# Reordering the gate search, the last norm and the expert products at the end of a two-block convolution and mixture kernel

### What is the reference?

```python
def _ln_t(v, eps=1e-05):
    m = jnp.mean(v, axis=-1, keepdims=True)
    s = jnp.var(v, axis=-1, keepdims=True)
    return (v - m) / jnp.sqrt(s + eps)

def _moe(tokens, router_w, w1, b1, w2, b2):      # tokens = _ln_t(t), 2048 x 64
    logits = tokens @ router_w.T                 # 8 experts
    probs = softmax(logits)
    rw, re = top_k(probs, 2)                     # ties go to the lower expert
    rw = rw / rw.sum(-1, keepdims=True)
    combine = zeros(N, 8).at[arange(N)[:, None], re].set(rw)
    out = tokens
    for e in range(8):
        h = gelu(tokens @ w1[e] + b1[e], approximate=False)
        out = out + combine[:, e:e + 1] * (h @ w2[e] + b2[e])
    return out
# the block gives t + _moe(...)
```

### Which lines change?

VectorE's chain for chunk 0 (search of the best two, gates, parts) now begins before the norm's refinement, and the operations of the refinement stand between its steps. The wide copy of the root, made by VectorE before, is made by ScalarE from the root of each token. The weights of chunk 0 come from exp(-d) and a reciprocal, in place of the hyperbolic tangent. The transposed weights of chunk 0 leave PSUM by VectorE, those of chunk 1 by ScalarE. The search of chunk 1 is split around the first two pairs. On TensorE the router's product for chunk 0 comes first, there are six `keep_clock` products in place of ten, and the order of the expert products and their PSUM banks differ.

```diff
-        MOE_CB, MOE_Y = [(0, 7), (3, 4)], [5, 6]
-        MOE_Z = [(1, 2), (3, 4)] * 2 + [(1, 2)] * 4
+        MOE_CB, MOE_Y = [(0, 7)] * 7 + [(1, 2)], [5, 6]
+        MOE_Z = [(1, 2), (3, 4)] * 4
...
-        TANH_UNITS, GATES_OUT_UNITS = [-1, 9], [5, 13]
+        WIDE_UNIT, TANH_UNIT, GATES_OUT_UNIT = 1, 5, 9
...
-            for t in range(NT):
-                ln_square(3, t)
-                ln_copy_out(3, t)
-                ln_inverse_root(3, t)
+            first_half = slice(0, NTOK // NT)
+
+            def ln_widen(t):
+                act.wait_ge(root_ready, t + 1)
+                act.activation(rstd_wide[:, t], token_rstd[:, 2 * JC * t:2 * JC * (t + 1)].unsqueeze(2)
+                               .to_broadcast([128, 2 * JC, C]), ACT.Copy).then_inc(ln_rstd, 1)
+
+            ln_square(3, 0)
+            ln_copy_out(3, 0)
+            ln_inverse_root(3, 0)
+            ln_square(3, 1)
+            ln_copy_out(3, 1)
+            act.wait_ge(top_ready, 1)
+            act.activation(top[:, 3, first_half], top[:, 2, first_half], ACT.Exp, scale=-1.0).then_inc(weight_exp, 1)
+            ln_widen(0)
+            ln_inverse_root(3, 1)
             act.preload_act_table_set("gelu_and_others")
...
-            tanh_of_tops(0)
...
             for u in range(NU):
                 gelu(u)
-                if u in GATES_OUT_UNITS:
-                    gates_out(GATES_OUT_UNITS.index(u))
-                if u == TANH_UNITS[1]:
+                if u == WIDE_UNIT:
+                    ln_widen(1)
+                if u == TANH_UNIT:
                     tanh_of_tops(1)
+                if u == GATES_OUT_UNIT:
+                    gates_out(1)
...
-            def gates(t):
-
-                dve.wait_ge(tanh_ready, t + 1)
-                signal(dve.tensor_scalar(top_of(4, t), top_of(3, t), 0.5, 0.5, ALU.mult, ALU.add))
-                step(dve.tensor_scalar(top_of(5, t), top_of(3, t), -0.5, 0.5, ALU.mult, ALU.add))
-                signal(dve.tensor_tensor(tok(comb, t), tok(mask1, t), every(4, t), ALU.mult))
-                step(dve.tensor_tensor(tok(comb2, t), tok(mask2, t), every(5, t), ALU.mult))
-                step(dve.tensor_tensor(tok(lg2, t), tok(comb, t), tok(comb2, t), ALU.add))
-
-            def gate_thirds(t):
...
+            def variance_eps(t):
+                dve.wait_ge(ln_log, 2 * 3 + t + 1)
+                signal(dve.tensor_scalar(var[:, t], ln_bank(3, t, 1)[:, 0:2 * JC], EPS[LN_EPS_COLUMN[3]], None,
+                                         ALU.add))
+
+            def newton_product(t):
+                dve.wait_ge(ln_root, 2 * 3 + t + 1)
+                signal(dve.tensor_tensor(g[t], var[:, t], root[:, t], ALU.mult))
+
+            def newton_rest(t):
+                signal(dve.scalar_tensor_tensor(r[t], g[t], -0.5, root[:, t], ALU.mult, ALU.mult))
+
+            def finished_root(t):
+                dve.scalar_tensor_tensor(tok2(token_rstd, t), r[t], 1.5, root[:, t],
+                                         ALU.add, ALU.mult).then_inc(root_ready, 1)
+
+            def search_and_gates():
+
+                dve.wait_ge(router_done, 1)
+                step(best(0))
+                step(equal_best(0))
+                step(best_keys(0))
+                step(best_key(0))
+                step(best_mask(0))
+                step(others(0))
+                variance_eps(0)
+                step(second_best(0))
+                newton_product(0)
+                step(best_difference(0))
+                newton_rest(0)
+                step(second_equal(0))
+                finished_root(0)
+                step(second_keys(0))
+                scaled_difference(0)
+                step(second_key(0))
+                step(second_mask(0))
+
+                dve.wait_ge(weight_exp, 1)
+                step(dve.tensor_scalar(top_of(5, 0), top_of(3, 0), 1.0, None, ALU.add))
+                step(dve.reciprocal(top_of(4, 0), top_of(5, 0)))
+                signal(dve.tensor_tensor(tok(comb, 0), tok(mask1, 0), every(4, 0), ALU.mult))
+                step(dve.tensor_tensor(top_of(5, 0), top_of(3, 0), top_of(4, 0), ALU.mult))
+                step(dve.tensor_tensor(tok(comb2, 0), tok(mask2, 0), every(5, 0), ALU.mult))
+                step(dve.tensor_tensor(tok(lg2, 0), tok(comb, 0), tok(comb2, 0), ALU.add))
+                ln_apply(3, 0)
 
                 dve.wait_ge(pool_done, POOL_TROWS)
+                by_tile = lambda tile: tok(tile, 0).rearrange("p (j h) e -> p j h e", h=NHALF)
+                place = lambda n: comb_parts[:, 0:JC, :].rearrange(
                     "p j (h x) -> p j h x", h=NHALF)[:, :, :, NE * n:NE * (n + 1)]
                 step(dve.tensor_copy(place(0), by_tile(lg2)))
+                variance_eps(1)
                 step(dve.tensor_tensor(by_tile(comb), by_tile(lg2), place(0), ALU.subtract))
+                newton_product(1)
                 step(dve.tensor_copy(place(1), by_tile(comb)))
+                newton_rest(1)
                 dve.tensor_tensor(place(2), by_tile(comb), place(1), ALU.subtract).then_inc(comb_ready, 1)
+                dve.wait_ge(dve_step, steps)
+                finished_root(1)
+
+            def gates_out(t):
+                dve.wait_ge(ct_done, t + 1)
+                dve.tensor_copy(chunk(comb_t16, t), ps[:, CT_BANK[t], :]).then_inc(ct_ready[t], 1)
 
...
             for i in range(IH):
                 involve(i)
             dve.wait_ge(in_moe, 16)
-            ln_refine(3, 0)
-            ln_widen(3, 0)
-            ln_token_root(0)
-            first_keys(0)
-            first_expert(0)
-            ln_apply(3, 0)
-            second_expert(0)
-            ln_refine(3, 1)
-            ln_widen(3, 1)
-            ln_token_root(1)
-            gates(0)
-            gate_thirds(0)
+            search_and_gates()
+            dve.wait_ge(logits_ready, 1)
+            step(best(1))
+            step(equal_best(1))
+            gates_out(0)
+            step(best_keys(1))
+            step(best_key(1))
+            weighted(0)
             ln_apply(3, 1)
-            first_keys(1)
-            weighted(0)
-            first_expert(1)
             weighted(1)
-            second_expert(1, experts_ready)
+            step(best_mask(1))
+            step(others(1))
+            step(second_best(1))
+            signal(best_difference(1))
+            step(second_equal(1))
+            scaled_difference(1)
+            step(second_keys(1))
+            step(second_key(1))
+            second_mask(1).then_inc(experts_ready, 1)
...
             ln_centre(3, 0)
             involve(3)
             pe.wait_ge(in_moe, 16)
+            router(0)
             ln_variance(3, 0)
-            pe.wait_ge(y2_ready, 3)
-            keep_clock(2, 2)
             ln_centre(3, 1)
-            keep_clock(2, 1)
-            router(0)
+            keep_clock(2, 3)
+            ln_variance(3, 1)
             keep_clock(2, 1)
             ln_spread(3, 0)
-            keep_clock(2, 3)
-            ln_variance(3, 1)
-            keep_clock(2, 3)
+            keep_clock(2, 2)
             router(1)
 
 
@@ -1377,7 +1441,7 @@
 
                 t, p, _ = UNITS[NHALF * v]
                 if v >= 2:
-                    pe.wait_ge(hg_ready, NHALF * (v - 1 if v <= 4 else v))
+                    pe.wait_ge(hg_ready, NHALF * (v - 1))
                 if v == 1:
                     pe.wait_ge(top_ready, 1)
                 pe.wait_ge(ln_out, 2 * 3 + t + 1)
@@ -1389,13 +1453,13 @@
                 t, p, _ = UNITS[NHALF * v]
                 if v == 0:
                     pe.wait_ge(logits_ready, 1)
-                if v == 1:
-                    pe.wait_ge(hg_ready, NHALF * 4)
-                if v >= 2:
-                    pe.wait_ge(hw_ready, NHALF * (v - 1))
+                if 1 <= v < NPAIR - 1:
+                    pe.wait_ge(hw_ready, NHALF * v)
+                if v == NPAIR - 1:
+                    pe.wait_ge(hg_ready, NHALF * v)
                 pe.wait_ge(ct_ready[t], 1)
                 for h in range(NHALF):
-                    pe.matmul(ps[:, MOE_CB[v % 2][h], :], comb_sel[half(h), 128 * p:128 * (p + 1)],
+                    pe.matmul(ps[:, MOE_CB[v][h], :], comb_sel[half(h), 128 * p:128 * (p + 1)],
                               chunk(comb_t16, t)[half(h), :], start=True, stop=True).then_inc(cb_done, 1)
 
             def output_bias(t):
@@ -1420,34 +1484,34 @@
                 last.then_inc(ct_done, 1)
 
             moe1(0)
-            moe1(1)
-            ln_spread(3, 1)
-            moe1(2)
             pe.wait_ge(ident_ready, 1)
             gates_transposed(0)
-            moe1(3)
+            moe1(1)
             pe.wait_ge(pool_done, POOL_CSEL)
             spread(0)
             output_bias(0)
+            ln_spread(3, 1)
             spread(1)
-            moe1(4)
+            moe1(2)
             moe2(0)
+            moe1(3)
             spread(2)
             moe2(1)
-            moe1(5)
+            moe1(4)
             spread(3)
```

(59 more changed lines are left out.)

### What does the profiler show before the change?

The page is one execution under the profiler, slowest core; times in us unless marked ns, Lnnn a source line. Parts: engine busy times, 40 slices in busy tenths (PEclk is TensorE's granted clock), DMA queues, the critical chain, the costliest instruction groups (busy, mean ns, idle before and its releaser), DMA issues.

```text
span 141.5 us, 2732 instructions
## 1 busy us (share of the span) xinstructions
PE 130.7 (92%) x1020; PEld 72.3 (51%) x1020; DVE 84.5 (60%) x233; ACT 78.4 (55%) x163; POOL 32.3 (23%) x56
## 2 busy tenths in 40 slices
PE   6999899999999999999999797989999998998991
PEld 2364766675645454433353276877777853222220
DVE  1364468767655147698443704467874796882872
ACT  3162379776535969995592245627804389626200
POOL 5499881000000071008910000000000000067000
PEclk9999999999999999999999999999999999999999
DMA  3980000000000000000000000000000000000012
GB/s 123 427 345 0 0 0 2 5 0 2 0 0 5 0 0 0 0 0 2 0 0 5 0 0 0 0 7 0 5 5 7 0 0 0 0 0 5 20 54 74
DMA packets 1453, 3.87 MB, mean 27 GB/s; under 512 B 160, under 2 KB 544, under 8 KB 1440
## 3 DMA queue, kind: packets, MB, share of 16 engines
q1 hardware_dynamic: 1008, 3.15, 5.5%
q10 hardware_dynamic: 432, 0.55, 1.1%
HBM read 3.17 MB, written 0.52 MB: 26 GB/s over the span
## 4 chain that ended last, share of the span: by engine, by line
PE 76%; DVE 11%; ACT 7%; issue 3%; DVEq 0%
PE ps L1189 9%; PE ps L1056 7%; PE ps L1034 6%; PE ps L1203 6%; PE ps L1099 5%; PE ps L1412 4%; PE ps L1385 4%; PE ps L1174 4%; PE ps L1039 4%; ACT a_sb L593 3%; PE ps L1047 3%; PE ps L1335 3%; PE ps L1110 2%; PE ps L1127 2%; PE ps L1271 2%
## 5 line engine op out<-in xcount | busy, mean ns | idle before, releaser
L1189 PE MATMUL ps<-h,ffn_sb 128*128 128x512 f32 x32 | 16.4, 599 | 0.0
L1056 PE MATMUL ps<-idle 128*128 128x512 bf16 x48 | 14.5, 415 | 1.2 <-DVE idle L625 1.2
L593 ACT ACTIVATE a_sb<-ps,moe_sb 128x512 f32<-128x512 f32 x16 | 10.0, 687 | 8.3 <-PE ps L1385 8.2
L511 ACT ACTIVATE h<-ps,bn_shift,bn_scale_in 128x512 f32<-128x512 f32 x16 | 12.2, 768 | 4.2 <-PE ps L1174 4.1
L422 ACT ACTIVATE sq<-ps 128x512 f32<-128x512 f32 x8 | 4.8, 597 | 17.4 <-PE ps L1034 17.3
L805 DVE TENSOR_TENSOR windows<-h,gate_b 128x512 f32<-128x512 f32 x16 | 10.8, 717 | 6.0 <-ACT h L519 4.1
L519 ACT ACTIVATE h<-ps,bn_shift,bn_scale 128x512 f32<-128x512 f32 x16 | 12.3, 770 | 3.3 <-PE ps L1189 2.9
L983 DVE TENSOR_TENSOR windows<-a_sb,ps 128x512 f32<-128x512 f32 x16 | 10.3, 683 | 5.3 <-issue 3.7
L396 POOL TENSOR_SCALAR top<-top 128x8 f32<-128x8 f32 x1 | 0.2, 198 | 52.5 <-ACT top L598 52.5
L1174 PE MATMUL ps<-a_sb,w_parts 128*128 128x512 f16 x32 | 9.5, 379 | 0.3 <-ACT h L511 0.2
L1412 PE MATMUL ps<-windows,moe_sb 128*64 128x512 f32 x32 | 9.6, 617 | 0.1
(11 more groups left out here) (224 smaller groups left out, 245.6 us busy)
## 6 DMA issues: line engine op xcount, KB each, us to landing
ffn_sb<-in_ffn SPq DMA_DIRECT2D x1, 968.0 KB, 6.1
moe_sb<-in_moe SPq DMA_DIRECT2D x1, 718.0 KB, 8.2
x_sb<-in_x SPq DMA_DIRECT2D x2, 256.0 KB, 3.5
conv_sb<-in_conv SPq DMA_DIRECT2D x1, 490.0 KB, 6.8
early_sb<-in_early ACTq DMA_DIRECT2D x1, 278.0 KB, 4.2
out<-centred SPq DMA_DIRECT2D x1, 256.0 KB, 2.0
early_sb<-in_early ACTq DMA_DIRECT2D x1, 129.0 KB, 3.3
out<-centred ACTq DMA_DIRECT2D x1, 128.0 KB, 1.8
```

Of the source, the lines that this page charges most:

```text
L511: act.activation(h1[:, u % 3, :], ps[:, FFN_Z1[u % 2], :], ACT.Relu, bias=bn_shift[:, p:p + 1], scale=bn_scale_in[:, p:p + 1]).then_inc(h1 ...
L593: act.activation(hg[:, u, :], ps[:, MOE_Z[u // NHALF][h], :], ACT.Gelu, bias=M("b1")[:, p:p + 1]).then_inc(hg_ready, 1)
L1056: pe.matmul(ps[:, bank, :], idle[:, 0:128], idle[:, :], start=True, stop=True)
L1189: pe.matmul(ps[:, FFN_Z2[u % 2], :], F("w2")[:, 128 * p:128 * (p + 1)], h1[:, u % 3, :], start=True, stop=True).then_inc(z2_done, 1)
```

### How long did it take before?

| | before |
|---|---|
| time, median of 3 runs (us) | 143.31 (143.28 to 143.69) |
| time of the profiled execution / its span (us) | 143.3 / 141.5 |
| busy: PE, DVE, ACT, POOL | 92%, 60%, 55%, 23% |
| share of the chain that ended last: PE, DVE, ACT | 76%, 11%, 7% |
| last product of the convolution's involution ends | 107.76 us |
| first expert product starts | 114.56 us |
| last expert product ends | 138.50 us |
| granted TensorE clock | 1.0 |

### What was predicted before the run?

The prediction took TensorE to set the end of the last stage, its list dense but for stalls. From 143.3 us it took 1.7 for stalls and 0.2 for an earlier first expert product: 141.4 us, range 140.6 to 142.8.

### Did it help?

The edit saved 1.3% of the run time.

| | before | changed |
|---|---|---|
| time, median (us) | 143.3 (142.76 to 143.69, 4 runs) | 141.1 (140.55 to 141.78, 4 runs) |
| ratio to before, 95% interval | | 0.9871 (0.9832 to 0.991) |
| the same in a second session | 142.71 (11 runs) | 141.03 (6 runs), ratio 0.9858 (0.9819 to 0.9897) |
| profiled execution / its span (us) | 143.3 / 141.5 | 140.55 / 138.7 |
| start of the last image's involution products (us) | 106.47 | 105.91 |

The kernel is faster by 1.3%. Two slow executions, one of the changed kernel in the second session (144.22 us) and one of the kernel with the wide roots on VectorE (144.28 us), both at a mean granted clock of 0.964, count in their medians and are left out of their ratios.

The account below looks back on a forecast made before the run.

Parts of the forecast that it names:

- the four terms: TensorE's idle times in the last stage: 0.54, 0.59, 0.59 and 0.41 us, together 2.13 us.
- The stalls: TensorE's idle time among the expert products, 2.13 us in all, of which 1.7 us was taken as recovered.
- The last pairs: Last two second-layer pairs on TensorE: 2.57 us where 2.16 would do, to run at TensorE's own pace.
- The gates: Chunk 0's gates on VectorE: their end was to move from 117.97 to near 115.4 us.
- The first expert product: Start of TensorE's expert products: estimated at 114.4 us against 114.56, a gain of 0.2 us.
- The strongest way to the other side: VectorE's long chain delays the first expert product by 3 us, 1.5 recovered: 144.8 us; chance of slower 0.07.

### Why was the prediction right?

The forecast was 141.4 us from 143.3, a gain of 1.9 us: 1.7 from TensorE's stalls among the expert products, 0.2 from an earlier first product. Measured were 141.1 us and a ratio of 0.9871 (0.9832 to 0.991), and 0.9858 in a second session: a gain of about 1.8 to 2.0 us by the ratios, 2.2 and 1.7 by the medians. That the sum came so near is in part luck: the stage gave more than was taken for it, the first product gave nothing, and one of the four terms rested on a wrong reading.

The main cause of the outcome: TensorE's list from the first to the last expert product was emptied of stalls, 23.94 us before and 21.71 after, with the same products. It took both halves of the change. With the early gates but the old order of the expert products, the part from the last image's involution to the last expert product took 31.32 us, against 32.03 before and 29.81 with the whole change; with the new order but the old gates it took 33.58 us, of which 1.51 us was a lower clock behind a wait of 2.42 us, so 32.07 without that (an estimate from the same products at full clock). Early gates give 0.7 us, the new order nothing, both together 2.2.

Point by point:

- *The stalls.* The forecast named 0.54 and 0.59 us before the first products with the weights of each chunk, 0.59 us in a second-layer pair that waited for weighted activations, and 0.41 us at the last two pairs, 2.13 in all, and took 1.7 of them. The first three went entirely, 1.72 us. The gain of the stage was 2.23 us, more than was forecast, since waits went that no row shows as idle time: from a weights product to the second-layer pair behind it lay 0.48 us (123.39 to 123.87) and now 0.31, and from a second-layer pair to the first-layer pair behind it 1.20 us (126.75 to 127.95) and now 1.01. The last pairs gave 0.14, and one new stall of 0.27 us came. That adds up to 1.95 us; the rest is spread over smaller differences between rows.
- *The last pairs* were said to run then at TensorE's own pace of 1.08 us a pair, as VectorE would have their weights one pair ahead. This step failed: before as after, they run at VectorE's pace. Each of the last products starts behind a multiply of VectorE, and these come 0.60 us apart. The weights product that releases the last four multiplies ended only at 132.01 us, and VectorE began at 132.11. From there to the end of the last expert product it takes 3.61 us, and in the kernel before it was 3.75 (134.76 to 138.51): 0.14 us was recovered, where the forecast named 0.41. Two pairs in 2.16 us were not to be had, as VectorE needs 2.48 us for their four multiplies and the last product ends 1.13 us behind them.
- *The gates* were forecast to end near 115.4 us on the old trace's clock. They ended 8.96 us behind the start of the last involution, which is 115.43 there. The price of a small step, read from the old trace (0.25 us from start to start, less for one that nothing waits for), carried the whole estimate.
- *The first expert product* was to come 0.2 us sooner. It came at the same distance, 8.10 us against 8.09. This step missed. It rested on four fillers fewer outweighing a longer chain, and they only offset it: the wide root waits on ScalarE behind the exponential, which waits for VectorE's difference of the best two, and transposes, two fillers and a router product still follow on TensorE. VectorE's norm of chunk 0 ended only 0.22 us before the product started, so this path left little to gain as well. With the tangent in place of the exponential, and this norm moved ahead of the gates, both were relieved, and the first product came 0.31 us sooner.
- *The strongest way to the other side*, that the one long VectorE chain holds the first product back, was a real danger that the ScalarE part of the change averts: with the wide roots written by VectorE again the first product came 0.44 us later and the whole took 0.99 us more (ratio 0.9946).
- *The exponential* was not priced. It is worth 0.90 us by the traces and 0.6 by the ratios: by the tangent, with VectorE's order adapted to it, the gates ended 1.0 us later and the ratio was 0.9915 (0.9885 to 0.9944). The tangent waits for the table load of 1.28 us on ScalarE, which must follow the logarithm and the exponential of chunk 1's root; the exponential needs no load. The Trainium skill, ScalarE: Activation LUTs, section "Table sets: the hidden batching unit", has logarithm and exponential in one set and advises to group calls by set and not by function; the trace agrees, as the exponential of the gates stands between those of the norm with no load of its own.

Not settled: three of ten executions of the changed kernel had a lower mean granted clock, two at 0.988 (1.1 us above the others of their session) and one at 0.964 (3.2 us above). The kernel before was at 1.000 in all 29 executions of the two later sessions. The drop also comes in two sister kernels of the changed one, in one of seven executions with the old order of products (0.987) and in four of ten with the wide roots on VectorE (0.988 three times, 0.964 once), so it most likely belongs to something that they share and not to chance on the chip. With the tangent, and with ten fillers, none of six executions each had it, which is too few to name the cause. No profile caught such an execution. A mean of 0.988 fits one stretch at the lower level like the one in the kernel with the new order alone, which by its row lowers the mean by 3.84 x 0.44 / 142.2 = 0.012: an estimate.

### What carries over to other kernels?

When the bounding engine's list is nearly dense, add up its stalls and ask which two things each of them waits for: a result that could come earlier, and a place in the list that could come later. Moving one of them alone gave 0.7 us and nothing here, moving both 2.2. A row without idle time can still hide waits: look at the weight loads and at what released them before calling a pace the engine's own, as with the last expert products here, which come 0.60 us apart because VectorE's multiplies do. An engine that is busy 60% of the span can still be the one whose next 0.6 us delays everything; look at the stage, and give a function that must wait for a table load a form that needs none.

### What did the runs show of the hardware that was not expected?

- TensorE stood for 2.42 us in the kernel with the new order alone, and then the granted clock was 0.56 over the next 3.84 us, which is nearly all at the lower of its two levels, 1.2 GHz; a pair of 1.13 us took 2.08. Its mean clock was 0.985 to 0.988 in all four executions. With waits of 1.15 us (with the tangent) it was 0.997 to 1.000 in all six. The Trainium skill, TensorE: Matmul & The Clock Gate, section "Part 1: The HAM clock gate", has the array at 1.2 GHz behind idle time. This trace agrees in that the drop came right behind the wait; no run changed the length of the wait alone.
- The two second-layer products of a pair, one for each half of the batch, run side by side on TensorE when both inputs are there: four rows of 0.59 to 0.64 us then take 1.01 us from their start to the next group's. When VectorE delivers the inputs one by one, the products come 0.60 us apart, 1.2 us a pair, and the profile shows no idle time between them.
